# Ending the blocks of a twelve-phase graph network kernel without the barrier's POOL drain

## The chip, the cores and the metric

The kernel runs on one core of one Trainium2 chip. Its time is the device time of one execution in microseconds (us), as a median of several runs. A profiled execution of the same program gives the trace from which the rows below are taken. The engines are named PE (TensorE), PEld (its weight loads), DVE (VectorE), ACT (ScalarE), POOL (GpSimd) and SP (SyncE). A trailing q, as in POOLq, means the engine's own sequencer: the part that reads the instruction stream, hands work to the engine, and itself runs branches, drains, semaphore instructions and the issue of transfers.

## What is computed

Four graph layers are applied one after the other to 12500 nodes of 64 features and 212500 edges that are sorted by their destination. After each layer the result is added to `x` and normalised over the features:

```python
x = _layernorm(x + _L0_gnn_ref(x, src, dst), axis=-1)
x = _layernorm(x + _L1_gnn_ref(x, edge_index, edge_attr_16, ...), axis=-1)
x = _layernorm(x + _L2_gnn_ref(x, edge_index, ...), axis=-1)
x = _layernorm(x + _L3_gnn_ref(x, node_vec1, src, dst, edge_weight1, edge_attr_64, ...), axis=-1)
```

Layer 0 is a sum of neighbours weighted by degrees, layer 1 is graph attention with a softmax over the edges of each destination, layer 2 is a plain sum followed by a batch norm, and layer 3 is a transformer layer whose keys and values come from both end nodes and the edge. What they share is this form:

```python
msg = h[src] * attn[:, :, None]
out = jnp.zeros((n, H, HD), h.dtype).at[dst].add(msg)
```

So every layer gathers one table row per edge, and sums (or takes a softmax sum) over runs of edges with the same destination.

## The kernel before

Edges lie as 128 partitions of 1664 columns. A column chunk has 64 columns, so there are 26 chunks. Every phase that runs over edges has POOL issue one indirect transfer per column (64 a chunk, 1664 a phase), each of which gathers 128 rows; DVE runs scans along the columns of the rows that came, and SP stores the running sums. The phases over nodes gather 98 times (`gather_nodes`, L763), do small work on DVE, ACT and PE, and two of them scatter 98 times (`scatter_nodes`, L773) and wait on POOL until all scatters have landed. A carry phase mends the sums across partitions and uses two indirect transfers of POOL.

`program` runs twelve phases in this order; the line is the one under which the trace lists the end of the phase's block:

| phase | line | indirect transfers of POOL in it |
|---|---|---|
| `first_phase` (layer 0 edges) | L262 | 1664 |
| `carry_phase` (four times) | L640 | 2 each |
| `first_nodes_phase` | L882 | 98 gathers, 98 scatters |
| `attention_phase` | L987 | 1 + 1664 |
| `attention_nodes_phase` | L1132 | 98 |
| `sum_phase` (layer 2 edges) | L543 | 1664 |
| `batchnorm_phase` | L1298 | 98 gathers, 98 scatters |
| `transformer_phase` | L1469 | 1 + 1664 |
| `result_phase` | L1723 | 98 |

Each phase opens an `ExitStack`. Its first entry is a `Memory` object whose `clear` is registered as a callback; its last is `nc.Block()`, in which each engine has its own program. On leaving, the stack unwinds backwards. First the block ends: every engine runs a drain, the four engines other than POOL report to POOL on one semaphore, POOL waits for a count of four and then releases them with another. Right behind it, with no other work between, comes `clear`:

```python
def clear(self):
    if self.sems:
        self.nc.clear_and_free_semaphores(self.sems)      # L70
        self.nc.all_engine_barrier(sem_only=True)         # L71
```

L70 becomes two instructions of POOL, a drain and `EVENT_SEMAPHORE_RANGE_CLEAR`. L71 is a second meeting of all engines, by semaphores alone. The next phase's programs begin behind it. Nothing is in flight across such a boundary: SP waits for its last stores in its own program before its block end.

In the built program the order at a block end on POOL is thus: drain (block), wait for four, release four, drain (L70), clear (L70), wait for four (L71), release four (L71), branch.

Of the kernel before, what the change touches and what calls it, by code (L numbers as in the profile page):

```python
# [260 lines left out]
def first_phase(nc, io, g, dram):  # L261
    with ExitStack() as stack:  # L262
# [13 lines left out]
        s_scan, s_zeros, s_upto, s_total = m.sem("scanned"), m.sem("zero_filled"), m.sem("upto"), m.sem("total")  # L276
        s_rows = [m.sem(f"rows{k}") for k in range(RING)]
        s_out = [m.sem(f"out{k}") for k in range(RING)]
        block = stack.enter_context(nc.Block())
        store = dram["run_sum"].rearrange("(p j) f -> p j f", p=P)  # L280

        @block.sync
# [251 lines left out]
def gather_chunk(pool, nc, slot, table, idx, rows, width, *sems):  # L534

    for u in range(STEP):
        pool.indirect_dma_start(out=rows[:, slot, u, 0:width], out_offset=None, in_=table,  # L537
                                in_offset=bass.IndirectOffsetOnAxis(ap=idx[:, slot, u:u + 1], axis=0)
                                ).then_inc(sems[u * len(sems) // STEP], 16)

def sum_phase(nc, io, g, dram, tag, table, extra):
    with ExitStack() as stack:  # L543
        m = Memory(nc, stack, tag)
        idx = m.sb("idx", [P, 2, STEP], U32)
        rows = m.sb("rows", [P, 2, STEP, FEAT])
        run = m.sb("run", [P, 2, STEP + 1, FEAT])
        s_idx = [m.sem(f"idx{h}") for h in range(2)]
        s_rows = [m.sem(f"rows{h}") for h in range(2)]
        s_out = [m.sem(f"out{h}") for h in range(2)]  # L550
        s_scan, s_carry, s_pass, s_keep = m.sem("scanned"), m.sem("carried"), m.sem("passed"), m.sem("keep_copied")
        work = extra(nc, m, io, g, dram)
        keep = m.ps("keep", [P, 2, STEP])
        block = stack.enter_context(nc.Block())
        store = dram["run_sum"].rearrange("(p j) f -> p j f", p=P)
        SC = FEAT // 8

        @block.sync
        def _(sp):
            for h in range(2):  # L560
                sp.sem_inc(s_out[h], 16)
                sp.dma_start(idx[:, h, :], io["src"][:, h * STEP:(h + 1) * STEP]).then_inc(s_idx[h], 16)
            with sp.Fori(0, CHUNKS // 2) as c:
                for h in range(2):
                    ch = 2 * c + h

                    sp.wait_ge(s_scan, (ch + 3) * SC)
                    sp.dma_start(store[:, ds(ch * STEP, STEP), :], run[:, h, 1:STEP + 1, :]).then_inc(s_out[h], 16)
                    sp.dma_start(idx[:, h, :], io["src"][:, ds((ch + 2) * STEP, STEP)]).then_inc(s_idx[h], 16)
            for h in range(2):  # L570
                sp.wait_ge(s_out[h], 16 + 16 * (CHUNKS // 2))
                sp.wait_ge(s_idx[h], 16 + 16 * (CHUNKS // 2))

        @block.gpsimd
        def _(pool):
            with pool.Fori(0, CHUNKS // 2) as c:
                for h in range(2):

                    pool.wait_ge(s_idx[h], (c + 1) * 16)
                    pool.sem_inc(s_pass, 1)  # L580

                    pool.wait_ge(s_scan, (2 * c + h + 1) * SC)
                    pool.sem_inc(s_pass, 1)
                    gather_chunk(pool, nc, h, table, idx, rows, FEAT, s_rows[h])

        @block.vector
        def _(dve):
            dve.sem_inc(s_scan, 2 * SC)
            nc.vector.memset(run[:, 1, STEP, :], 0.0).then_inc(s_carry, 1)
            work["dve_first"](dve)  # L590
            with dve.Fori(0, CHUNKS // 2) as c:
                for h in range(2):
                    ch = 2 * c + h
                    work["dve"](dve, ch)

                    dve.wait_ge(s_out[h], (c + 1) * 16)

                    dve.wait_ge(s_scan, (ch + 2) * SC)
                    dve.wait_ge(s_carry, ch + 1)
                    nc.vector.tensor_copy(keep[:, h, :], g["keep"][:, ds(ch * STEP, STEP)]).then_inc(s_keep, 1)  # L600
                    nc.vector.tensor_copy(run[:, h, 0, :], run[:, 1 - h, STEP, :]).then_inc(s_carry, 1)

                    dve.wait_ge(s_keep, ch + 1)
                    dve.wait_ge(s_carry, ch + 2)
                    dve.wait_ge(s_rows[h], (c + 1) * 16 * STEP)
                    dve.sem_inc(s_pass, 1)
                    with dve.Fori(0, SC) as k:
                        for u in range(8):
                            f = k * 8 + u
                            last = scan(nc, run[:, h, :, :], rows[:, h, :, :], keep[:, h, :],  # L610
                                        f, FEAT, FEAT, ALU.mult, ALU.add)
                        last.then_inc(s_scan, 1)
            work["dve_last"](dve)

        @block.scalar
        def _(act):
            work["act"](act)

        @block.tensor
        def _(pe):  # L620
            work["pe"](pe)

def scan(nc, run, data, keep, f, rw, dw, op0, op1, df=None):

    flat = run.rearrange("p j f -> p (j f)")
    dflat = data.rearrange("p j f -> p (j f)")
    df = f if df is None else df
    return nc.vector.tensor_tensor_scan(out=flat[:, ds(f + rw, STEP, rw)], data0=keep,  # L629
                                        data1=dflat[:, ds(df, STEP, dw)], initial=flat[:, ds(f, 1)],  # L630
                                        op0=op0, op1=op1)

def carry_phase(nc, g, dram, tag, softmax):
# [5 lines left out]
    with ExitStack() as stack:  # L640
# [12 lines left out]
        s_end, s_row, s_dve, s_pe, s_act, s_fixed = (m.sem("end_in"), m.sem("row_in"), m.sem("dve"), m.sem("pe"),  # L653
                                                     m.sem("act"), m.sem("fixed"))
        s_turned, s_ready, s_exp, s_mend = m.sem("turned"), m.sem("ready"), m.sem("exp"), m.sem("mend")
        block = stack.enter_context(nc.Block())
        np_ = 3 if softmax else 2
        planes = [0, 1, 2] if softmax else [0, 2]

# [221 lines left out]
def first_nodes_phase(nc, io, g, dram):  # L881
    with ExitStack() as stack:  # L882
# [14 lines left out]
                                                   m.sem("spread"))  # L897
        prod = NodeProduct(nc, m, g, "", x, w, ATT,
                           lambda k, ps: nc.vector.tensor_copy(tab[:, 2 * k:2 * k + 2, :], ps))
        block = stack.enter_context(nc.Block())  # L900

        @block.sync
        def _(sp):
# [82 lines left out]
def attention_phase(nc, io, g, dram):  # L986
    with ExitStack() as stack:  # L987
# [13 lines left out]
        s_start, s_w, s_scan, s_dve, s_pass = m.sem("start"), m.sem("w"), m.sem("scanned"), m.sem("dve"), m.sem("passed")  # L1001
        s_score, s_read, s_exp, s_expd = m.sem("score"), m.sem("score_read"), m.sem("to_exp"), m.sem("exp_done")
        s_grow = m.sem("grow_done")
        block = stack.enter_context(nc.Block())
        store = dram["run_softmax"].rearrange("(p j) f -> p j f", p=P)
        spread = dram["at_dst1"][0:EPAD, :].rearrange("(p j) f -> p j f", p=P)
        STEPS = 12
# [123 lines left out]
def attention_nodes_phase(nc, io, g, dram):  # L1131
    with ExitStack() as stack:  # L1132
# [8 lines left out]
        s_in, s_dve, s_x, s_out = (m.sem(n) for n in ("in", "dve", "x", "out"))  # L1141
        s_acc = [m.sem(f"acc_in{k}") for k in range(PARTS)]
        inner, outer = Norm(nc, m, g, "i", y, acc, stat), Norm(nc, m, g, "o", x, acc, stat)
        block = stack.enter_context(nc.Block())

        @block.sync
        def _(sp):
# [43 lines left out]
def over_blocks(v, blocks=BLKS):  # L1191

    return v[:, :].unsqueeze(1).to_broadcast([P, blocks, FEAT])
# [101 lines left out]
def batchnorm_phase(nc, io, g, dram):  # L1295

    with ExitStack() as stack:  # L1298
# [25 lines left out]

        starts = sorted(set(range(0, REAL, PPAIR)) | set(range(REAL, BLKS, PPAIR)) | {REAL})
        runs = list(zip(starts, starts[1:] + [BLKS]))
        block = stack.enter_context(nc.Block())

        def total_of(what, part, half):

# [133 lines left out]
def transformer_phase(nc, io, g, dram):  # L1464
# [4 lines left out]
    with ExitStack() as stack:  # L1469
# [20 lines left out]
        (s_w, s_start, s_scan, s_dve, s_pass, s_near, s_turn, s_tp, s_mm, s_k, s_v, s_alpha, s_exp, s_expd) = (  # L1490
            m.sem(n) for n in ("w", "start", "scanned", "dve", "passed", "near", "turned", "times", "mm", "k_read",
                               "v_read", "alpha", "to_exp", "exp_done"))
        block = stack.enter_context(nc.Block())
        store = dram["run_softmax"].rearrange("(p j) f -> p j f", p=P)
        spread = dram["at_dst3"][0:EPAD, :].rearrange("(p j) f -> p j f", p=P)
        STEPS = 14
# [225 lines left out]
def result_phase(nc, io, g, dram, out):  # L1722
    with ExitStack() as stack:  # L1723
# [10 lines left out]
        s_acc = [m.sem(f"acc_in{k}") for k in range(PARTS)]  # L1734
        prod = NodeProduct(nc, m, g, "", y, w, FEAT,
                           lambda k, ps: nc.vector.tensor_tensor(tmp[:, 2 * k:2 * k + 2, :], ps, over_blocks(b, 2), ALU.add))  # L1736
        block = stack.enter_context(nc.Block())

        @block.sync
        def _(sp):  # L1740
# [160 lines left out]
```

## Time and profile before

| | us |
|---|---|
| median of 3 runs | 9509.34 |
| lowest and highest | 9507.92, 9510.52 |
| the profiled execution's own time | 9510.05 |
| its span, first to last instruction | 9508.2 |
| POOL busy in it | 6946.8 (73%) |
| DVE busy in it | 4945.4 (52%) |
| PE busy in it | 2697.6 (28%) |

The profiled execution lies 0.7 us above the median, and 1.85 us of it are outside the span. Engine busy times leave out drains, branches and semaphore instructions; those are found by asking for the instructions of one source line. Such a row gives how many there were, the shortest, median and longest duration in ns, and when the first and the last began. The duration of a drain is how long the sequencer stood at it, which includes the engine's work still queued ahead.

### The profile page before, as it was taken

How to read it: one execution, taken by the hardware profiler on the slowest of the kernel's cores; microseconds unless marked ns; L12 is line 12 of the kernel's file. 1: busy time of each engine (PE TensorE's matmuls, PEld its weight loads, DVE VectorE, ACT ScalarE, POOL GpSimd, SP SyncE). 2: the span in 40 equal slices, each digit the busy share in tenths (PEclk: the TensorE clock that was granted, in tenths of full speed). 3: DMA queues.
4: the chain of work that ended last, by engine and by line, in shares of the span. 5: the costliest groups of instructions: out<-in, count | busy, mean ns of one | idle time of the engine just before them, and what ended most of it. 6: DMA issues, size and time to landing. Idle time of an engine off the chain costs nothing. (4 is left out here: it accounts for less than half of the span.)

```text
span 9508.2 us, 68049 instructions
## 1 busy us (share of the span) xinstructions
PE 2697.6 (28%) x14951; PEld 1890.5 (20%) x14951; DVE 4945.4 (52%) x13882; ACT 938.3 (10%) x1711; POOL 6946.8 (73%) x7263
## 2 busy tenths in 40 slices
PE   5533211001000000000199400000044666666661
PEld 4422210001000000000033100000023444444441
DVE  9999654122233333333622222222257998989884
ACT  5200000000000000000177300000010000000000
POOL 7777777767777777777577777777667777777764
PEclk9999999996555555555599755555566777777775
DMA  1244332321222222222266311111234333333321
GB/s 46 67 164 167 131 107 86 124 93 57 53 67 61 67 68 68 68 68 63 95 228 232 136 48 56 46 53 53 65 87 150 135 136 134 136 133 136 138 98 53
DMA packets 374929, 944.33 MB, mean 99 GB/s; under 512 B 149927, under 2 KB 170539, under 8 KB 347368
## 3 DMA queue, kind: packets, MB, share of 16 engines
q0 software_dynamic: 232128, 246.24, 11.3%
q1 hardware_dynamic: 69544, 354.58, 9.8%
q10 hardware_dynamic: 73088, 341.95, 9.3%
q14 instruction: 148, 1.21, 0.0%
q8 instruction: 21, 0.34, 0.0%
HBM read 503.59 MB, written 438.68 MB: 99 GB/s over the span
## 5 line engine op out<-in xcount | busy, mean ns | idle before, releaser
L537 POOL DMA_INDIRECT edges_rows<-table,edges_idx x3328 | 3148.4, 946 | 1020.3 <-issue 1020.0
L537 POOL DMA_INDIRECT edges_rows<-x,edges_idx x1664 | 1570.8, 944 | 531.6 <-issue 506.6
L326 POOL DMA_INDIRECT first_rows<-table,first_src x1344 | 1289.3, 959 | 409.7 <-issue 409.7
L629 DVE TENSOR_TENSOR_SCAN edges_run<-edges_keep,edges_run,edges_rows 128x64 f32 x1664 | 444.8, 336 | 1638.9 <-DMA edges_rows<-x,edges_idx 1601.1
L629 DVE TENSOR_TENSOR_SCAN edges_at<-edges_factors,edges_at 128x64 f32<-128x64 f32 x3432 | 844.2, 325 | 0.0
L457 DVE TENSOR_TENSOR_SCAN first_rows<-first_flags,first_rows 128x64 f32<-128x64 f32 x1664 | 401.4, 323 | 682.3 <-DMA first_rows<-table,first_src 379.0
L1072 DVE TENSOR_TENSOR edges_delta<-edges_rows,edges_at 128x256 f32<-128x256 f32 x26 | 11.3, 436 | 1309.1 <-DMA edges_rows<-table,edges_idx 1309.1
L1126 PE MATMUL edges_score<-edges_w_edge,edges_attr 128*128 128x32 f32 x416 | 93.9, 402 | 1999.4 <-DMA edges_attr<-in_e 1999.4
L1702 PE MATMUL edges_turned<-g_ident,edges_rows 128*128 128x128 f32 x1664 | 498.4, 390 | 475.7 <-DMA edges_rows<-table,edges_idx 377.5
L151 PE MATMUL first_count<-first_oh_lo,first_oh_hi 128*98 128x128 bf16 x3328 | 404.1, 315 | 804.0 <-DVE first_oh_lo L125 804.0
L744 PE MATMUL carry_ps<-g_ident,carry_both 128*68 128x128 f32 (+1 forms) x10 | 3.0, 422 | 2185.8 <-DVE carry_rpk L690 2185.8
L151 PEld LDWEIGHTS first_count<-first_oh_lo,first_oh_hi 128*98 128x98 bf16 x3328 | 360.2, 202 | 847.9 <-DVE first_oh_lo L125 847.9
L1717 PE MATMUL edges_keys<-edges_w_kv,edges_weight 128*128 128x128 f32 x1664 | 396.6, 326 | 354.8 <-DVE edges_weight L1605 354.8
L1126 PEld LDWEIGHTS edges_score<-edges_w_edge,edges_attr 128*128 128x128 f32 x416 | 90.6, 330 | 2002.7 <-issue 2002.7
L629 DVE TENSOR_TENSOR_SCAN edges_run<-edges_falls,edges_run,edges_rows 128x64 f32 x1664 | 435.1, 335 | 31.5 <-issue 14.6
L1705 PE MATMUL edges_turned<-g_ident,edges_at 128*64 128x128 f32 x3328 | 450.3, 358 | 0.0
L1702 PEld LDWEIGHTS edges_turned<-g_ident,edges_rows 128*128 128x128 f32 x1664 | 320.9, 241 | 642.8 <-issue 442.1
L744 PEld LDWEIGHTS carry_ps<-g_ident,carry_both 128*68 128x68 f32 (+1 forms) x10 | 1.1, 152 | 2187.1 <-DVE carry_rpk L690 2187.1
L629 DVE TENSOR_TENSOR_SCAN edges_run<-edges_factors,edges_run 128x64 f32<-128x64 f32 x1728 | 428.3, 325 | 0.0
L125 DVE TENSOR_TENSOR first_oh_lo<-first_iota,first_flags 128x1408 bf16<-128x1408 bf16 (+1 forms) x208 | 404.5, 1945 | 0.0
L326 POOL DMA_INDIRECT first_rows<-in_x,first_src x320 | 308.5, 964 | 100.9 <-issue 97.2
L1717 PEld LDWEIGHTS edges_keys<-edges_w_kv,edges_weight 128*128 128x128 f32 x1664 | 301.3, 226 | 398.0 <-DVE edges_weight L1605 366.7
(298 smaller groups left out, 5996.9 us busy)
## 6 DMA issues: line engine op xcount, KB each, us to landing
run_softmax<-edges_run SPq DMA_DIRECT2D x52, 2304.0 KB, 8.4
at_dst<-first_zeros ACTq DMA_DIRECT2D x26, 4224.0 KB
edges_at<-at_dst ACTq DMA_DIRECT2D x26, 4224.0 KB, 13.3
run_sum<-first_rows SPq DMA_DIRECT2D x26, 2048.0 KB, 7.5
edges_rows<-table,edges_idx POOLq DMA_INDIRECT x3328
edges_attr<-in_e ACTq DMA_DIRECT2D x26, 2048.0 KB
weight<-edges_weight ACTq DMA_DIRECT2D x26, 2048.0 KB
run_sum<-edges_run SPq DMA_DIRECT2D x26, 2048.0 KB, 7.1
```

Source lines behind the costliest of these rows:

```text
L125: nc.vector.tensor_tensor(hist["oh_lo"][:, s, 0:own, :], hist["iota"][:, :].unsqueeze(1).to_broadcast([P, own, P]), bc(lo, P), ALU.is_equa ...
L151: last = nc.tensor.matmul(hist["count"][0:HI, c0:c0 + P], hist["oh_hi"][:, s, u, :], hist["oh_lo"][:, s, u, :], start=False, stop=False, s ...
L326: pool.indirect_dma_start(out=rows[:, k, u, :], out_offset=None, in_=io["x"] if ch < RAW else dram["table0"], in_offset=bass.IndirectOffse ...
L457: last = nc.vector.tensor_tensor_scan(out=line, data0=t.keep[:, ch % 2, :], data1=line, initial=rows[:, (ch - 1) % RING, STEP - 1, f:f + 1 ...
L537: pool.indirect_dma_start(out=rows[:, slot, u, 0:width], out_offset=None, in_=table, in_offset=bass.IndirectOffsetOnAxis(ap=idx[:, slot, u ...
L629: return nc.vector.tensor_tensor_scan(out=flat[:, ds(f + rw, STEP, rw)], data0=keep, data1=dflat[:, ds(df, STEP, dw)], initial=flat[:, ds( ...
L744: last = nc.tensor.transpose(ps[0:sums, n * P:(n + 1) * P], both[:, plane, :], g["ident"][:, :])
L1072: step(nc.vector.tensor_tensor(fall, rows[:, h, :, FEAT:FEAT + HEADS], at[:, h, 1:STEP + 1, :], ALU.add))
L1126: last = nc.tensor.matmul(score[:, h, k * 8 * HEADS:(k + 1) * 8 * HEADS], attr[:, h, k, :], w_edge[:, :], start=True, stop=True)
L1702: nc.tensor.matmul(out, rows[:, h, j:j + 2, :].rearrange("p a f -> p (a f)"), g["ident"][:, :], start=True, stop=False, skip_group_check=True)
L1705: last = nc.tensor.matmul(out[a * FEAT:(a + 1) * FEAT, :], at[:, h, 1 + j + a, FEAT:2 * FEAT], g["ident"][:, :], start=False, stop=a == 1, ...
L1717: last = nc.tensor.matmul(bank[:, i % 2, k * P:(k + 1) * P], weight[:, h, 4 * i + k, :], w_kv[:, part * P:(part + 1) * P], start=True, sto ...
```

## The change

All nine places where a block is made (they make the twelve blocks, since the carry phase runs four times) get one argument:

```diff
-        block = stack.enter_context(nc.Block())
+        block = stack.enter_context(nc.Block(no_gpsimd_drain=True))
```

The places are the functions `first_phase`, `sum_phase`, `carry_phase`, `first_nodes_phase`, `attention_phase`, `attention_nodes_phase`, `batchnorm_phase`, `transformer_phase` and `result_phase`. `Memory.clear` is as it was.

In the built program this does two things at each of the twelve block ends. POOL's drain there is gone: POOL has 25 drains before (twelve of block ends, twelve of L70, one at the program's start) and 13 after. And PE, DVE, ACT and SP keep their drain, but where this one drain waited for the barrier's semaphore and counted it up itself, a drain without semaphores is now followed by a semaphore instruction that does so: each of the four engines has twelve semaphore instructions more. All other instructions stand in the same order on every engine. On POOL a block end now reads: wait for four, release four, drain (L70), clear (L70), wait for four (L71), release four (L71), branch.

## Rows read from the trace of the kernel before

**Rows 1.** The page's busy times, and what gather lines cost: busy, mean ns | idle before.

```profile
PE 2697.6 (28%) x14951; PEld 1890.5 (20%) x14951; DVE 4945.4 (52%) x13882; ACT 938.3 (10%) x1711; POOL 6946.8 (73%) x7263
...
L537 POOL DMA_INDIRECT edges_rows<-table,edges_idx x3328 | 3148.4, 946 | 1020.3 <-issue 1020.0
```

**Rows 2.** Instructions of the block end L882: durations ns min/median/max, starts us.

```profile
L882 DVEq DRAIN  x1: 225/225/225, 2292.1 to 2292.1; - x1
...
L882 SPq DRAIN  x1: 13/13/13, 2297.2 to 2297.2; - x1
L882 POOLq COMPARE_BRANCH  x1: 43/43/43, 2402.7 to 2402.7; - x1
L882 POOLq DRAIN  x1: 9198/9198/9198, 2402.9 to 2402.9; - x1
```

**Rows 3.** Instructions of the block end L1298.

```profile
L1298 SPq DRAIN  x1: 7/7/7, 7118.4 to 7118.4; - x1
L1298 POOLq COMPARE_BRANCH  x1: 38/38/38, 7145.9 to 7145.9; - x1
L1298 POOLq DRAIN  x1: 9196/9196/9196, 7146.1 to 7146.1; - x1
```

**Rows 4.** POOL's last work ahead of L882 and L1298, first work behind: start, us.

```profile
2400.61 0.96 POOL L773 DMA_INDIRECT at_dst<-nodes_at,g_firstrow  x1 [0.31 <-issue]
...
2413.52 0.98 POOL L1033 DMA_INDIRECT edges_start<-table,g_dst  x1 [11.96 <-POOLq L71]
...
7143.60 0.95 POOL L773 DMA_INDIRECT at_dst<-nodes_tab,g_firstrow  x1 [0.30 <-issue]
```

**Rows 5.** POOL's drain at the six other large block ends, by source line.

```profile
L262 POOLq DRAIN  x1: 20260/20260/20260, 2095.0 to 2095.0; - x1
...
L987 POOLq DRAIN  x1: 20127/20127/20127, 4485.7 to 4485.7; - x1
...
L543 POOLq DRAIN  x1: 20115/20115/20115, 6783.0 to 6783.0; - x1
...
L1132 POOLq DRAIN  x1: 24592/24592/24592, 4678.9 to 4678.9; - x1
...
L1469 POOLq DRAIN  x1: 24048/24048/24048, 9225.6 to 9225.6; - x1
...
L1723 POOLq DRAIN  x1: 27020/27020/27020, 9432.7 to 9432.7; - x1
```

**Rows 6.** POOL's last work ahead of each of those six drains' ends: start, us.

```profile
2109.04 0.95 POOL L326 DMA_INDIRECT first_rows<-table,first_src  x1 [0.30 <-issue]
...
4499.59 0.94 POOL L537 DMA_INDIRECT edges_rows<-table,edges_idx  x1 [0.30 <-issue]
...
6796.92 0.94 POOL L537 DMA_INDIRECT edges_rows<-x,edges_idx  x1 [0.30 <-issue]
...
4694.49 0.94 POOL L763 DMA_INDIRECT nodes_acc<-run_softmax,g_lastrow  x1 [0.30 <-issue]
...
9239.45 0.94 POOL L537 DMA_INDIRECT edges_rows<-table,edges_idx  x1 [0.30 <-issue]
...
9449.26 1.37 POOL L763 DMA_INDIRECT nodes_acc<-run_softmax,g_lastrow  x1 [0.30 <-issue]
```

**Rows 7.** SP's drain and POOL's barrier instructions at L262 and L1132, by source line.

```profile
L262 POOLq EVENT_SEMAPHORE  x2: 17/17/17, 2133.6 to 2133.7; - x2
...
L262 SPq DRAIN  x1: 7/7/7, 2133.6 to 2133.6; - x1
...
L1132 POOLq EVENT_SEMAPHORE  x2: 17/17/17, 4716.7 to 4716.8; - x2
```

**Rows 8.** Drains with little or nothing new behind POOL: the four carry blocks, and L70.

```profile
L640 POOLq DRAIN  x4: 215/215/223, 2141.9 to 9310.8; - x4
...
L70 POOLq DRAIN  x12: 65/91/143, 2133.8 to 9507.7; - x12
```

**Rows 9.** DVE's first scan on the last gathered rows before L262.

```profile
2111.51 0.59 DVE L457 TENSOR_TENSOR_SCAN first_rows<-first_flags,first_rows 128x64 f32<-128x64 f32 x2 [64.25 <-DMA first_rows<-table,first_src]
```

More of the change, by code:

```diff
@@ L553, in sum_phase @@
         keep = m.ps("keep", [P, 2, STEP])
-        block = stack.enter_context(nc.Block())
+        block = stack.enter_context(nc.Block(no_gpsimd_drain=True))
         store = dram["run_sum"].rearrange("(p j) f -> p j f", p=P)
@@ L655, in carry_phase @@
         s_turned, s_ready, s_exp, s_mend = m.sem("turned"), m.sem("ready"), m.sem("exp"), m.sem("mend")
-        block = stack.enter_context(nc.Block())
+        block = stack.enter_context(nc.Block(no_gpsimd_drain=True))
         np_ = 3 if softmax else 2
@@ L899, in first_nodes_phase @@
                            lambda k, ps: nc.vector.tensor_copy(tab[:, 2 * k:2 * k + 2, :], ps))
-        block = stack.enter_context(nc.Block())
+        block = stack.enter_context(nc.Block(no_gpsimd_drain=True))
         @block.sync
@@ L1003, in attention_phase @@
         s_grow = m.sem("grow_done")
-        block = stack.enter_context(nc.Block())
+        block = stack.enter_context(nc.Block(no_gpsimd_drain=True))
         store = dram["run_softmax"].rearrange("(p j) f -> p j f", p=P)
@@ L1143, in attention_nodes_phase @@
         inner, outer = Norm(nc, m, g, "i", y, acc, stat), Norm(nc, m, g, "o", x, acc, stat)
-        block = stack.enter_context(nc.Block())
+        block = stack.enter_context(nc.Block(no_gpsimd_drain=True))
         @block.sync
@@ L1326, in batchnorm_phase @@
         runs = list(zip(starts, starts[1:] + [BLKS]))
-        block = stack.enter_context(nc.Block())
+        block = stack.enter_context(nc.Block(no_gpsimd_drain=True))
         def total_of(what, part, half):
@@ L1492, in transformer_phase @@
                                "v_read", "alpha", "to_exp", "exp_done"))
-        block = stack.enter_context(nc.Block())
+        block = stack.enter_context(nc.Block(no_gpsimd_drain=True))
         store = dram["run_softmax"].rearrange("(p j) f -> p j f", p=P)
@@ L1736, in result_phase @@
                            lambda k, ps: nc.vector.tensor_tensor(tmp[:, 2 * k:2 * k + 2, :], ps, over_blocks(b, 2), ALU.add))
-        block = stack.enter_context(nc.Block())
+        block = stack.enter_context(nc.Block(no_gpsimd_drain=True))
         @block.sync
```

## Prediction

> **What bounds the kernel now.** I read the page first. POOL is the busiest engine, 73% of the span, and the rest of its time is mostly the 0.30 us between two gathers that the page calls issue [rows 1]: in the phases over edges POOL issues a transfer every 1.25 us and DVE follows. The change touches none of that. It touches only the twelve places where all engines meet, and at such a place just one thing counts: which engine comes last, and what runs between its arrival and the start of the next phase. The busy times hide this, so I asked for the instructions of each block end by source line.
>
> The block ends fall into three kinds.
>
> At L882 and L1298 POOL comes last. SP stood at its drain at 2297.2, POOL left its program at 2402.7, began its drain at 2402.9 and stood there for 9.198 us; the next phase's first POOL work began at 2413.52 [rows 2, 4]. L1298 looks the same: SP ready at 7118.4, POOL's drain from 7146.1 for 9.196 us [rows 3]. These 18.4 us are on the path.
>
> At the six other large ends POOL's drain took 20 to 27 us [rows 5], but most of this is the engine finishing gathers that the sequencer had already handed over. What the drain itself costs is its end less the end of POOL's last gather [rows 5, 6]: L262 2115.3 less 2110.0 = 5.3; L987 4505.8 less 4500.5 = 5.3; L543 6803.1 less 6797.9 = 5.3; L1132 4703.5 less 4695.4 = 8.1; L1469 9249.65 less 9240.39 = 9.3; L1723 9459.7 less 9450.6 = 9.1. All of it was hidden. POOL waits for the last arrival only at 2133.6 in L262, 18.3 us after its drain ended, and at 4716.7 in L1132, 13.2 us after, the smallest such gap of the six [rows 5, 7].
>
> At the four carry ends the drain takes 0.22 us, behind two indirect transfers [rows 8].
>
> **The change part by part.** The block's drain of POOL goes. What stands next on POOL is the drain of L70, which the change keeps. In the trace it takes 0.07 to 0.14 us in all twelve cases [rows 8], but it always follows a drain that has just been done, with nothing between. In the new kernel it is the first drain behind the phase's gathers. So the question of this case is what a POOL drain's 5 to 9 us are.
>
> Either they are work that the drain starts and that is done when the drain is run (call it a bill that is paid on demand), or they are something that POOL finishes by itself after its last transfer and that a drain only waits for. Two rows decide between them. At L882 POOL's last scatter was issued by 2401.57, 1.33 us before the drain began; at L1298 by 7144.55, 1.5 us before. All scatters had landed, since POOL had waited for that. A wait for work that runs by itself would have been shorter in the second case by the 0.2 us difference. The drains took 9.198 and 9.196 us [rows 2 to 4]. That is a duration counted from the drain's start, so I take it as work on demand. It isn't the landing of data either: at L262 DVE had started on the last gathered rows at 2111.51, yet the drain ran to 2115.3 [rows 5, 9].
>
> If so, the sum is this.
> - L882, L1298: the 9.2 us move from the block's drain to L70's. Both stand alone on the path, and only the short second drain, about 0.1 us each, is saved: -0.2 us.
> - L262, L987, L543, L1132, L1469, L1723: the same bill now comes due at L70, which POOL reaches only after the last engine has arrived. There it has no cover: the four others already wait at L71. Added: 5.3 + 5.3 + 5.3 + 8.1 + 9.3 + 9.1 = 42.4 us, less six short drains of 0.09 that it replaces, 0.6: +41.8 us. The cover was the tail of DVE's scans and SP's last store, 13 us and more; the change puts the bill behind that cover.
> - Four carry ends: 0.22 us at the block goes, L70's rises from 0.07 to about that: four times -0.07, -0.3 us.
> - The other engines' extra semaphore instruction: 17 to 51 ns long in the kinds the trace has, and POOL's two stand 0.1 us apart [rows 7]. It counts only on the engine that comes last, SP in the six large ends with a covered drain: 6 x 0.08 = +0.5 us. SP's own drain is 7 ns [rows 7], so splitting it loses nothing else.
>
> Together 41.8 - 0.2 - 0.3 + 0.5 = +41.8 us. Against the profiled execution: 9510.05 + 41.8 = 9551.9, and against the median, 0.7 us lower, 9551. Nothing takes it back later: no transfer is in flight over a boundary, and each phase starts from a meeting of all engines, so a later start shifts all behind it.
>
> The bill's size is known only from drains that ran while the last gather was still landing or just after. If part of these tails was waiting for landing, it is smaller at L70: at L262 from 2111.5 on, 3.8 us instead of 5.3. Taking some 1.5 us off each of the six gives +33 us, 9542; should every drain cost the 9.2 of L882, the six give 55 instead of 42, 9564. I keep the measured tails as the middle.
>
> **The rivals.** *POOL finishes by itself.* The tail is asynchronous, and a drain only waits for it. Then the 13 us and more before L70 cover it in the six phases exactly as before, and at L882 and L1298 the L70 drain starts 0.2 us after where the block's did and ends when it ended. Result: no change, 9509. For it speaks that a drain by name waits, and that two transfers of the carry phase leave only 0.2 us behind, as a backlog would. Against it speaks the equality 9.198 and 9.196. It would decide for "no change" as soon as POOL works its tail off within 13 us of idleness, even if it does nothing in the first 1.5. [...]
>
> *The bill is not presented again.* The drain of the block is a costly kind and the one of L70 a cheap kind whatever went before. Then 2 x 9.2 at L882 and L1298 and 4 x 0.22 at the carry ends go, 0.5 comes: -18.8, 9490.5. This is what the change is worth if it does what its name says. For it speaks that L70 was cheap twelve times out of twelve [rows 8]; against it, that each was a second drain in a row, and that both are the same operation on the same engine in the built program. [...]
>
> *A larger bill.* Left undrained through the phase end, POOL pays 9.2 or more everywhere: 9564 and above.
>
> **How the numbers follow.** Work on demand: 0.58, times of 9542 to 9560. POOL finishes by itself: 0.26, at 9509 within 2 us. The bill not presented: 0.12, around 9490.5. A larger bill: 0.04. The forecast is that of the first, 9551, its own range 9542 to 9560. The range over cases takes in the first two, 9506 to 9560, and leaves out 0.16. A measurement of this kernel can tell about 0.2%, 19 us, from no change: the first and last case are slower by that, 0.62; the second is the same; the third, at -18.8 us, lies on the bound and is halved. Faster 0.06, same 0.32, slower 0.62.
>
> **What the new profile would show.** In the rows of L70, POOL's drain: about 5.3 us behind L262, L987 and L543, 8 to 9 behind L1132, L1469, L1723, L882 and L1298, and about 0.2 four times. Its twelve durations alone separate the cases: if six are 0.1 and two 9.2, POOL finishes by itself; if all are 0.1, the bill is gone. The end of each block should be reached by SP at the same distance from its phase's start as now, and no phase should be longer inside. I would be wrong if the large ends differ in kind, say L70 dear behind scatters alone, or if a phase's inner length moved.

## The result: 9486.4 us, and where the 23 us went

| | median us | runs |
|---|---|---|
| before, same chip | 9509.61 (9507.92 to 9513.43) | 12 |
| after | 9486.42 (9484.37 to 9489.30) | 12 |

The ratio is 0.9975 [0.9967, 0.9983]: the changed kernel is 23.2 us faster, where the forecast was 42 us slower. The profiled execution took 9486.49 us with a span of 9484.7. Other chips were used further down; their kernel before stood at 9509.3, 9513.2 and 9529.6, so every experiment is set against the kernel before of its own chip. On the chip at 9529.6, and in the trace of the first run of experiment 5, each phase over edges is 3 to 4 us longer in any kernel (its gathers come 1.251 us apart instead of 1.249), but not in experiment 6's trace of the changed kernel, which took 9488.98 where its other eight runs took 9503.77 to 9506.78.

The page shows that the work is the same; busy POOL time and the gathers are where they were [rows 1].

```profile
PE 2706.3 (29%) x14951; PEld 1896.5 (20%) x14951; DVE 4937.0 (52%) x13882; ACT 938.2 (10%) x1711; POOL 6944.8 (73%) x7263
...
L537 POOL DMA_INDIRECT edges_rows<-table,edges_idx x3328 | 3147.5, 946 | 1017.3 <-issue 1014.8
```

The row that separates the cases of the forecast is POOL's drain at L70, listed by source line. The columns are count: shortest/median/longest in ns, first to last start in us.

```profile
L70 POOLq DRAIN  x12: 59/84/138, 2133.5 to 9484.3; - x12
```

All twelve are cheap, as in the kernel before [rows 8]. At none of the twelve boundaries are the 5 to 9 us paid. The block end L882 in the new kernel, and below it the rows of the kernel before that [rows 2] leave out:

```profile
L882 ACTq EVENT_SEMAPHORE  x2: 17/17/17, 2289.3 to 2402.2; - x2
L882 PEldq EVENT_SEMAPHORE  x2: 51/51/51, 2292.1 to 2402.2; - x2
L882 DVEq EVENT_SEMAPHORE  x2: 21/21/21, 2292.7 to 2402.2; - x2
L882 SPq EVENT_SEMAPHORE  x2: 17/17/17, 2296.7 to 2402.2; - x2
L882 POOLq EVENT_SEMAPHORE  x2: 17/17/17, 2402.1 to 2402.2; - x2
L882 ACTq DRAIN  x1: 519/519/519, 2288.7 to 2288.7; - x1
L882 PEldq DRAIN  x1: 1160/1160/1160, 2290.9 to 2290.9; - x1
L882 DVEq DRAIN  x1: 225/225/225, 2292.4 to 2292.4; - x1
L882 SPq COMPARE_BRANCH  x1: 33/33/33, 2296.5 to 2296.5; - x1
L882 SPq DRAIN  x1: 13/13/13, 2296.6 to 2296.6; - x1
L882 POOLq COMPARE_BRANCH  x1: 33/33/33, 2401.9 to 2401.9; - x1
```

```profile
L882 POOLq EVENT_SEMAPHORE  x2: 17/17/17, 2412.1 to 2412.2; - x2
L882 ACTq DRAIN  x1: 519/519/519, 2289.5 to 2289.5; - x1
L882 PEldq DRAIN  x1: 632/632/632, 2291.1 to 2291.1; - x1
...
L882 SPq EVENT_SEMAPHORE  x1: 17/17/17, 2412.3 to 2412.3; - x1
L882 ACTq EVENT_SEMAPHORE  x1: 17/17/17, 2412.3 to 2412.3; - x1
L882 DVEq EVENT_SEMAPHORE  x1: 21/21/21, 2412.3 to 2412.3; - x1
L882 PEldq EVENT_SEMAPHORE  x1: 51/51/51, 2412.3 to 2412.3; - x1
```

Before, each of the five engines has one drain, POOL's two semaphore instructions follow when its own is done (2412.1 and 2412.2), and the four others have one each behind them (2412.3). Now the four have two each, one right behind their drain and one at POOL's release (2402.2), and POOL has no drain. Over the whole trace POOL has 25 drains before and 13 now, the four others 13 each in both, and each of the four has twelve semaphore instructions more (SP 62 instead of 50). What L70 has behind its drain, and L71, in the new kernel:

```profile
L70 POOLq EVENT_SEMAPHORE_RANGE_CLEAR  x12: 88/137/289, 2133.6 to 9484.4; - x12
...
L71 SPq EVENT_SEMAPHORE  x24: 17/17/17, 2133.5 to 9484.7; - x24
L71 ACTq EVENT_SEMAPHORE  x24: 17/17/17, 2133.5 to 9484.7; - x24
L71 DVEq EVENT_SEMAPHORE  x24: 21/21/21, 2133.6 to 9484.7; - x24
L71 PEldq EVENT_SEMAPHORE  x24: 51/51/51, 2133.6 to 9484.7; - x24
L71 POOLq EVENT_SEMAPHORE  x24: 17/17/17, 2134.0 to 9484.6; - x24
```

The second meeting is two semaphore instructions an engine, 24 in twelve meetings, without a drain. No transfer is in flight over a boundary in either profile: the last DMA packet ends 0.83 to 10.12 us ahead of each clear before and 0.85 to 1.07 us ahead of it now, and the next one starts 0.99 us or more behind it.

POOL leaves its program at 2401.9 and has released the others by 2402.2; before, it left at 2402.7 and stood at the drain until 2412.1 [rows 2]. POOL's own timeline (start us, length us; in brackets the idle time ahead and what ended it) over this boundary, and over L1298:

```profile
2399.78 0.95 POOL L773 DMA_INDIRECT at_dst<-nodes_at,g_firstrow  x1 [0.30 <-issue]
2403.43 0.98 POOL L1033 DMA_INDIRECT edges_start<-table,g_dst  x1 [2.70 <-POOLq L71]
...
7131.04 0.95 POOL L773 DMA_INDIRECT at_dst<-nodes_tab,g_firstrow  x1 [0.30 <-issue]
7134.94 0.98 POOL L1534 DMA_INDIRECT edges_start<-quer,g_dst  x1 [2.94 <-POOLq L71]
```

From the end of the last scatter to the first work of the next phase POOL was idle for 11.96 us before [rows 4] and is for 2.70 now: 9.26 us less at L882. L1298 has the same 2.94 us.

The length of each phase, from one clearing of its semaphores at L70 to the next, in both profiled executions, gives the account:

| phases | before | after | difference |
|---|---|---|---|
| nodes behind L882, nodes behind L1298 | 269.99, 320.08 | 260.59, 311.99 | -9.40, -8.09 |
| four carry phases (L640) | 8.48, 15.10, 8.31, 15.10 | 8.12, 14.86, 8.02, 14.94 | -1.05 together |
| first edges (L262) | 2133.95 | 2133.63 | -0.32 |
| attention edges (L987) | 2126.55 | 2125.27 | -1.28 |
| plain edges (L543) | 2110.19 | 2108.31 | -1.88 |
| transformer edges (L1469) | 2140.59 | 2139.06 | -1.53 |
| nodes with a covered drain (L1132, L1723) | 162.95, 196.55 | 163.01, 196.57 | +0.08 together |

Together -23.5, against -23.56 between the two profiled executions. Two exposed drains and four small ones are the bulk. The 5 us of the four phases over edges rest on one pair of traces: a second trace of the changed kernel (experiment 6) gives 0.0, 0.8, 1.8 and 0.7 us less than this one of before, 3.3 together. Two things needed experiments: why the drain isn't paid any more, and where the 3 to 5 us of the phases over edges come from.

### The profile page after: what moved, and what is told of

The parts are those of the page before. It is cut to its first block and busy times, and to the rows that moved or that the text cites. A ratio compares the mean times of both kernels' runs of the same rounds, so it can differ in the third digit from the quotient of the medians.

```text
span 9484.7 us, 68085 instructions
## 1 busy us (share of the span) xinstructions
PE 2706.3 (29%) x14951; PEld 1896.5 (20%) x14951; DVE 4937.0 (52%) x13882; ACT 938.2 (10%) x1711; POOL 6944.8 (73%) x7263
## 5 line engine op out<-in xcount | busy, mean ns | idle before, releaser
L537 POOL DMA_INDIRECT edges_rows<-table,edges_idx x3328 | 3147.5, 946 | 1017.3 <-issue 1014.8
L537 POOL DMA_INDIRECT edges_rows<-x,edges_idx x1664 | 1570.1, 944 | 532.0 <-issue 506.9
```

## Experiments

**1. Is the L70 drain another kind, or was there nothing left to pay?** A plain drain is put ahead of the semaphore clear, behind the meeting of all engines, so that POOL reaches it after long idleness.

```diff
     def clear(self):
         if self.sems:
+            self.nc.gpsimd.drain()
             self.nc.clear_and_free_semaphores(self.sems)
```

> The changed kernel with one plain drain of POOL added behind each block's barrier, right ahead of the L70 drain, so at the very place where the L70 drain took 0.1 us. Theory K (two kinds): a plain drain is the costly kind wherever it stands, and the L70 drain is a cheap kind. Then the added drain takes about 9.2 us at the ends of L882 and L1298, and 5 to 9 us at the six other large ends although POOL has been idle for 13 us or more; the kernel takes about 9486 + 18.4 + 42.4 = 9547. Theory S (POOL finishes by itself, and needs more than 1.5 us for it): the six take 0.1 us and two take 9 us, 9505. Theory P (place: a drain is dear only right behind POOL's own program, not behind a barrier): all twelve take 0.1 us, 9487.

Measured: 9548.65 against 9513.17, ratio 1.0036 [1.0023, 1.0050]. The added drain (now on line 70; the old one moves to 71), all twelve, then one by one behind L262, L882, L987, L1132, L1298 and L1469:

```profile
L70 POOLq DRAIN  x12: 215/5288/9204, 2134.1 to 9539.9; - x12
...
L70 POOLq DRAIN  x1: 5292/5292/5292, 2134.1 to 2134.1; - x1
...
L70 POOLq DRAIN  x1: 9198/9198/9198, 2408.9 to 2408.9; - x1
...
L70 POOLq DRAIN  x1: 5284/5284/5284, 4544.1 to 4544.1; - x1
...
L70 POOLq DRAIN  x1: 8048/8048/8048, 4727.7 to 4727.7; - x1
...
L70 POOLq DRAIN  x1: 9196/9196/9196, 7169.4 to 7169.4; - x1
...
L70 POOLq DRAIN  x1: 9204/9204/9204, 9318.7 to 9318.7; - x1
...
L71 POOLq DRAIN  x12: 65/88/137, 2139.4 to 9547.9; - x12
```

**2. Does the cheap drain do the work, or throw it away?** The plain drain is put behind the clear instead.

```diff
             self.nc.clear_and_free_semaphores(self.sems)
+            self.nc.gpsimd.drain()
             self.nc.all_engine_barrier(sem_only=True)
```

> The changed kernel with a plain drain of POOL behind L70 (its drain and its clear) in place of ahead of it. Theory D (the L70 drain discards what a plain drain would pay for): the plain drain takes 0.1 us at all twelve ends, 9487 to 9488. Theory L (the L70 drain leaves the bill as it is): about 9.2 us at L882 and L1298 and 5 to 9 at the six others, 9547.

Measured: 9489.84 against 9513.17, ratio 0.9975 [0.9965, 0.9985], the same as the changed kernel. L70's drain and the plain one behind it, on line 71:

```profile
L70 POOLq DRAIN  x12: 59/84/138, 2134.1 to 9487.7; - x12
...
L71 POOLq DRAIN  x12: 40/48/49, 2134.6 to 9487.9; - x12
```

Behind L70's resetting drain and clear a plain drain costs 0.04 to 0.05 us; ahead of them it took 5.28 to 9.20 at the eight large ends (experiment 1). The two instructions (0.06 to 0.14 us and 0.09 to 0.29 us) run once a phase in any version of this kernel (x12 in every trace), and what the plain drain would have been long for is not charged behind them. No run separates the two, so which of them takes the charge away stays open. That is why the block's drain was pure cost here: 9.2 us each at L882 and L1298.

**3. What sets the price?** Plain drains among the gathers over nodes, each after all earlier transfers have landed, at chosen counts since the last drain. The kernel's time says nothing here.

```diff
+        if b + 1 in drains:
+            for k in range(b // PBLK + 1):
+                pool.wait_ge(sems[k], 16 * min(PBLK, b + 1 - k * PBLK))
+            pool.drain()
```

> The changed kernel with plain drains of POOL put among the 98 node gathers, each behind a wait for all gathers issued so far to have landed: in first_nodes_phase after every 14, in attention_nodes_phase after 28, 42 and 28, in batchnorm_phase after 98, in result_phase after 1, 2, 4, 8, 16, 32 and 35. Theory N (a plain drain pays per indirect transfer issued since the last drain): the prices already seen are 8.05 us for 98 and 5.28 at phases whose last chunk had 64, both 82 ns a transfer; so 14 cost 1.2 us, 28 cost 2.3, 42 cost 3.5, 98 cost 8.05, and 1, 2, 4, 8, 16, 32, 35 cost about 0.1, 0.2, 0.4, 0.7, 1.4, 2.7, 2.9. Theory T (a step: few transfers are free, many cost a fixed 5 to 9 us): the small groups all take 0.2 us. A theory of waiting for landing gives 0.1 to 0.2 for all of them.

Behind 1, 2, 4, 8, 16 and 98 transfers:

```profile
L769 POOLq DRAIN  x1: 133/133/133, 9327.2 to 9327.2; - x1
...
L769 POOLq DRAIN  x1: 209/209/209, 9331.8 to 9331.8; - x1
...
L769 POOLq DRAIN  x1: 369/369/369, 9339.0 to 9339.0; - x1
...
L769 POOLq DRAIN  x1: 691/691/691, 9351.4 to 9351.4; - x1
...
L769 POOLq DRAIN  x1: 1344/1344/1344, 9375.2 to 9375.2; - x1
...
L769 POOLq DRAIN  x1: 8057/8057/8057, 6981.6 to 6981.6; - x1
```

From 1 to 98 that is (8.057 - 0.133)/97 = 0.082 us for each indirect transfer issued since the last drain, all of them landed, and 0.05 of its own. With 28 and 42 transfers it took 2.35 and 3.47; the line gives 2.35 and 3.49. The carry ends' 0.22 us behind two transfers [rows 8] lie on it, and 8.05 behind 98 gathers.

But 196 transfers cost 9.20, as much as 112 would. The 5.28 us behind 1664 gathers is what 64 cost, and their index chunks have 64 gathers on one semaphore. At L1469 as many gathers cost 9.20, what 112 cost, and there 16 gathers share a semaphore. One more run asked how the limit works, with a drain behind 98 gathers and 21 scatters in one phase over nodes and behind 98 and 27 in the other:

```diff
+        if b + 1 == drain_at:
+            pool.wait_ge(sem, 16 * drain_at)
+            pool.drain()
```

> The changed kernel with one plain drain in first_nodes_phase behind 98 gathers (seven semaphores of 14) and 21 scatters, and one in batchnorm_phase behind 98 gathers and 27 scatters, each with all landed. At 82 ns a transfer the 9.20 us seen for 196 transfers are 112 entries. Theory C (a plain cap at 112): both take 9.2 us. Theory G (a group of transfers with one semaphore is dropped whole, oldest first, when the count reaches a limit between 113 and 126, which also gives 112 for 196 here and for the chunks of four times 16, and 64 for chunks of 64): 119 gives 9.8 us if the limit is above it and 8.6 otherwise; 125 gives 10.3 or 9.1. Theory P (only the price per transfer, without any dropping): 9.8 and 10.3.

```profile
L777 POOLq DRAIN  x1: 8634/8634/8634, 2308.7 to 2308.7; - x1
...
L777 POOLq DRAIN  x1: 9130/9130/9130, 7068.6 to 7068.6; - x1
```

119 transfers cost what 105 would (0.05 + 105 x 0.082 = 8.66) and 125 what 111 would (9.15). Both are 14 short, and 14 gathers share one semaphore. A constant cap falls (both would be 9.2), and so does a price on every transfer (9.8 and 10.3). My estimate from these durations, which fits all prices seen, is a list of limited length, from which the oldest group on one semaphore is dropped whole when the list is full, somewhere between 113 and 119 entries. It is inferred from durations alone; no run shows such a list.

**4. Do the two exposed ends carry the whole gain?** Once with only L882 and L1298 changed, once with only the other ten.

```diff
     # two blocks: nine of after's edits back but for first_nodes and batchnorm
-        block = stack.enter_context(nc.Block(no_gpsimd_drain=True))
+        block = stack.enter_context(nc.Block())
```

> The kernel before with the new argument only in first_nodes_phase (L882) and batchnorm_phase (L1298). If the 9.2 us of these two exposed drains are the whole gain at them: -18.4 us, 9491. If the edge phases' shorter inner lengths in the new trace (1.3 to 1.9 us in L987, L543, L1469) come from these two, the time is nearer to 9487.

> The kernel before with the new argument everywhere but in first_nodes_phase and batchnorm_phase. Four carry ends at 0.22 us give -0.9; the six covered drains give nothing by the sum on record: 9508.7. If the 4 to 5 us that the measured gain has beyond the 18.8 of the rival come from these ten, 9504.

Measured: two ends 9501.18, ratio 0.9986 [0.9977, 0.9995], -12.0 us; ten ends 9507.88, ratio 0.9993 [0.9984, 1.0002], -5.3. Their sum, -17.3, is 6 us short of the whole. The two drains are gone in the first kernel (its two phases over nodes are 10.0 and 10.2 us shorter), but its transformer phase takes 2149.98 us instead of 2140.59. So 9.4 us were given back behind the boundary. POOL's timeline at the start of that phase, in the kernel before and in the kernel with two ends changed; the L537 row is the first gather of its chain:

```profile
7156.74 0.98 POOL L1534 DMA_INDIRECT edges_start<-quer,g_dst  x1 [12.19 <-POOLq L71]
7162.23 0.96 POOL L537 DMA_INDIRECT edges_rows<-table,edges_idx  x1 [4.51 <-issue]
```

```profile
7136.20 0.98 POOL L1534 DMA_INDIRECT edges_start<-quer,g_dst  x1 [2.95 <-POOLq L71]
7150.21 0.96 POOL L537 DMA_INDIRECT edges_rows<-table,edges_idx  x1 [13.03 <-issue]
```

And in the changed kernel:

```profile
7134.94 0.98 POOL L1534 DMA_INDIRECT edges_start<-quer,g_dst  x1 [2.94 <-POOLq L71]
7137.75 0.96 POOL L537 DMA_INDIRECT edges_rows<-table,edges_idx  x1 [1.83 <-DMA edges_idx<-in_src]
```

POOL waits there at L1541 for a 32 KB load of indices that SP issues at L1502, while ACT issues a load of 4224 KB at L1663. In the changed kernel SP's issue comes 0.52 us into the phase and ACT's at 0.53, and POOL passes L1541 at 2.98. Before, both come at 0.54 and POOL passes at 5.65. With two ends changed ACT comes at 0.84 and SP at 0.88, and POOL passes at 14.17. In these traces a few hundredths of a microsecond by which one load is issued ahead of the other go with whether the small one comes late. The delay also seems to vary between executions: the eleven runs with two ends changed spread over 10.9 us (9492.99 to 9503.92), the twelve of the changed kernel over 4.9.

**5. Is it that order?** The kernel with two ends changed, in which ACT now waits for the indices before it issues its load:

```diff
             act.sem_inc(s_v, 2)
+            act.wait_ge(s_idx[0], 16)
             for h in range(2):
                 act.dma_start(at[:, h, 1:STEP + 1, :], ...)
```

> The kernel of the run with two blocks changed, in which transformer_phase was 9.4 us longer than in the kernel before; there ACT's 4224 KB load (L1663) was issued 0.04 us ahead of SP's 32 KB load of the first indices (L1502), and POOL's first gather of the loop started 15.2 us into the phase in place of 4.0. Here ACT waits for the first indices to land before it issues its loads. Theory R (the two loads race at the phase's start and the small one queues behind the large one): the first gather starts at about 4 us and the time falls by 9 to 11 us, to 9491. Rival (the phase's length came from somewhere else in it): the time stays at 9501.

Measured: 9491.78 (10 runs) against 9509.28, ratio 0.9981 [0.9972, 0.9990], -17.5 us. By the medians of the two chips that is 5.5 us less than without the wait, where 9 to 11 were expected from the one trace. The gather chain starts early:

```profile
7150.37 0.98 POOL L1534 DMA_INDIRECT edges_start<-quer,g_dst  x1 [2.94 <-POOLq L71]
7152.92 0.97 POOL L537 DMA_INDIRECT edges_rows<-table,edges_idx  x1 [1.57 <-issue]
```

Now the parts, medians of different chips, add up: -17.5 and -5.3 make -22.8, against -23.2. The wait does more than order the two issues, since ACT's load is now issued at 2.70 us into the phase, after the small one has landed; so it shows that with the large load held back POOL passes L1541 at 2.70 us into the phase instead of 14.17, and not how small a lead is enough.

The same wait in the kernel before should then win a little:

```diff
     # the kernel before, all drains kept
             act.sem_inc(s_v, 2)
+            act.wait_ge(s_idx[0], 16)
```

> The kernel before with that one wait alone (ACT's loads of transformer_phase wait for the first indices). In the kernel before POOL's first loop gather started 6.6 us into the phase against 4.0 in the changed one. Theory R: it starts at 4.0, and the phase and the kernel are 1.5 to 2.6 us shorter. Rival: no difference.

It gave 9509.32 against 9509.28, ratio 1.0000 [0.9991, 1.0008]: a miss for the kernel's time. POOL passes L1541 at 2.32 us instead of 5.65 and the profiled phase is 2.1 us shorter, as expected, yet the median doesn't move. What takes the 2 us back isn't shown, and they lie inside the interval. The changed kernel with an even leaner start (indices first, ACT's second load behind its first, DVE's wait for weights behind its first 132 scans) was no better either:

```diff
-            dve.wait_ge(s_w, 32)
...
             head(spread_scans(0, 0, QROW))
+            dve.wait_ge(s_w, 32)
...
+            act.wait_ge(s_idx[0], 16)
             for h in range(2):
+                if h:
+                    act.wait_ge(s_at[0], 16)
```

> The changed kernel with the start of transformer_phase reordered: ACT's first 4224 KB load waits for the first indices, its second waits for the first to land (they took 25.1 us together), and DVE's wait for the small weights (16.3 us idle ahead of L1579) stands behind the first 132 scans. DVE can begin its scans about 10 us earlier if the first load alone lands in some 14 us: the kernel then takes about 9476 to 9480. If the scans aren't on the path at the start, 9487.

9487.47 against 9509.28, ratio 0.9977 [0.9967, 0.9986], -21.8: the second miss. The phase's first store came 6.5 us earlier, at 150.1 us into the phase instead of 156.6, but the distance to the next store grew from 78.9 to 84.3. What DVE gains at the start is lost again: by the third store 0.5 of the 6.5 us is left.

**6. Is the rest real, and does it belong to the program?** Three kernels once more on another chip, side by side: the changed one, the one with ten ends changed, and the one before.

```diff
     # the same source as after, as the kernel with ten ends, and as before
```

> The changed kernel once more, to have it on the same chip as the next one and a second trace of it. 23 us below the kernel before, 9486 to 9490; transformer_phase within 1 us of the first trace's length.

> The ten blocks other than the two with scatters, once more. On the first chip this was 5.3 us below the kernel before, where four carry ends can give 0.9. Theory A (the six covered drains give nothing, and the rest was the start of phases: 2.6 us in transformer_phase, 0.6 in attention_phase, as the first traces had it): 3 to 5 us below the kernel before. Theory B (the surplus was scatter between runs): 1 us below.

> The kernel before once more, for a second trace. If the start of transformer_phase belongs to the program, POOL's first loop gather there starts again at about 6.6 us and SP's first issue in attention_phase at 0.8; if it is a race that falls either way, they differ between the two traces.

Measured against 9529.62: after 9504.98, ratio 0.9974 [0.9964, 0.9984], -24.6; ten ends 9524.33, ratio 0.9994 [0.9985, 1.0003], -5.3 again; before 9530.72, ratio 1.0000 [0.9990, 1.0010]. Each interval for the ten ends just includes 1, but two chips give the same -5.3, and the four carry phases of this kernel are only 0.1 and 0.4 us shorter together in its two traces. The start of the transformer phase in the second trace of before:

```profile
7170.30 0.98 POOL L1534 DMA_INDIRECT edges_start<-quer,g_dst  x1 [12.18 <-POOLq L71]
7178.92 0.97 POOL L537 DMA_INDIRECT edges_rows<-table,edges_idx  x1 [7.63 <-issue]
```

The same program, with the same 0.54 and 0.54 us of the two issues, starts its chain at 9.8 us into the phase here and at 6.6 in the first trace. These are two chips, and the gathers are 1.252 us apart here and 1.249 there, so it isn't shown that the tie alone makes the difference. With SP 0.01 to 0.04 us ahead the short start is there on every chip: the chain starts at 4.0 us in both traces of the changed kernel, at 4.1 and 4.0 in the two with ten ends changed, and at 3.95 to 4.15 in all eight traces with this phase's block changed and no wait added at its start.

In that same set the ten ends' kernel has a transformer phase 4.7 us shorter than before's (2143.47 against 2148.14). That alone is nearly the -5.3 of that chip. It isn't so on the chip of experiment 4, where the transformer phase gives 0.6 and the plain edges 1.3.

The gain in the plain edges is in every trace of a kernel whose block is changed there, and it sits at the phase's end. From the end of its last gather to the clear the phase takes 29.35 to 29.46 us in the five traces of kernels that keep this block's drain and 27.90 to 28.05 in the eight that don't (experiment 1 with its added drain left aside). The difference is DVE's loop of eight scans a pass. Here are two passes in the last chunk, first in the kernel before, then in the changed one:

```profile
6804.92 2.24 DVE L629 TENSOR_TENSOR_SCAN edges_run<-edges_keep,edges_run,edges_rows 128x64 f32 x8 [0.30 <-issue]
6807.46 2.24 DVE L629 TENSOR_TENSOR_SCAN edges_run<-edges_keep,edges_run,edges_rows 128x64 f32 x8 [0.30 <-issue]
```

```profile
6792.59 2.14 DVE L629 TENSOR_TENSOR_SCAN edges_run<-edges_keep,edges_run,edges_rows 128x64 f32 x8 [0.20 <-issue]
6794.93 2.14 DVE L629 TENSOR_TENSOR_SCAN edges_run<-edges_keep,edges_run,edges_rows 128x64 f32 x8 [0.20 <-issue]
```

A pass starts every 2.54 to 2.55 us in the former traces and every 2.34 us in the latter, in every second chunk from the phase's start on, so POOL's drain is not what slows it. Ahead of the last chunk the longer passes are covered: from the first gather's start to the last one's it is 2076.43 us before and 2075.97 in the changed kernel. The last chunk's eight, 0.20 us longer each, are 1.6 us by that, against the 1.4 to 1.5 us of the phase's end. The scans are the same instructions in the same order; why the loop is slower stays open. So does the attention phase's gain (1.3 us, and 0.8 in the second trace), where SP's first issue is 0.41 us earlier (0.40 against 0.81 us into the phase) and the chain of gathers starts 0.7 us earlier.

## Why the prediction was wrong, step by step

**What bounds the kernel, and which block ends are exposed: right.** Of the eight large ends POOL comes last at L882 and L1298 alone, 9.2 us each; those two phases gave 17.5 of the 23.5 us. The covered drains were free: the nodes phases that end at L1132 and L1723 moved by 0.08 us together.

**That rival's own sum, -18.8, was 4.4 us short.** Its 18.4 for the two ends held. The four carry ends gave 1.05 instead of 0.9. The +0.5 for the other engines' extra semaphore instruction is there: from SP's drain to the clear the six ends where SP comes last take 0.06 us longer each (L262: 0.37 before, 0.43 now), 0.4 together. The rest, some 4 us in the phases over edges, wasn't in the sum: I wrote that each phase starts from a meeting of all engines, so that a shift passes on unchanged. It doesn't. At the start of the transformer phase SP's small load and ACT's large one were issued at 0.54 and 0.54 us before, at 0.52 and 0.53 in the changed kernel and at 0.88 and 0.84 with two ends changed, and with that order went anything from nothing in the kernel's time (experiment 5, the kernel before) to 9.4 us of a phase (experiment 4). In the plain edges 1.4 to 1.5 us came from a shorter pass of a DVE loop, whose cause is open.

**Range and chances.** The range began at 9506 because only 0.12 stood behind the true case; "same" and "slower" together had 0.94. What could have broken the tie were the operands of the two drains in the built program, and they should have been read rather than weighed.

## What to carry to other kernels

When a change removes one of two adjacent operations that look alike, compare their operands in the built program before you let the second inherit the first's price: what a drain of POOL cost here went with its kind (0.06 to 0.14 us for the resetting one, up to 9.20 for the plain one) and with the indirect transfers issued since the last one. A plain drain of POOL behind indirect transfers cost about 0.08 us a transfer, up to 9.20 us, here; look for block ends that POOL reaches last, where it was paid in full (the two phases became 9.40 and 8.09 us shorter), and don't count the ones that another engine's tail covers (+0.08 us together at L1132 and L1723). Where a small load that starts a long chain and a large load are issued by two engines at the same moment, look at when the small one is there in several traces (POOL passed at 2.98 to 14.17 us here) and try a wait that orders them: by the medians of two chips it took 5.5 us off where the chain had started at 15.15 us into the phase, and none where it had started at 6.6.

## What the hardware showed that I hadn't expected

- Two kinds of POOL drain: the plain one pays about 0.05 us plus 0.082 us for each indirect transfer since the last drain, even 57 us after the last one; the resetting one takes 0.06 to 0.14 us, and a plain drain behind it and its clear only 0.04 to 0.05 us.
- The price levels off: 9.20 us behind 196 transfers, 5.28 behind 1664 in groups of 64, 9.20 behind 1664 in groups of 16, 8.63 behind 119 and 9.13 behind 125.
- The drains at one block's end differ by engine: at L882 in the kernel before SP's took 13 ns, DVE's 225, ACT's 519, and POOL's 9198. POOL's resetting drain took 59 to 138 ns in the changed kernel.
- A 32 KB load issued 0.04 us behind a 4224 KB load on another engine let POOL pass 14.17 us into the phase; issued 0.01 us ahead of it, at 2.98 us; in a tie, at 5.65 and 8.78 us in two executions of the same program on two chips.
- The same loop of eight DVE scans took 2.55 us a pass in the kernel before and 2.34 in the changed one; the cause is open.
